# Moving layer-norm statistics, one convolution tap and one product between the engines in the first stage of a metaformer kernel

### What does this kernel compute?

```python
def _ln_c(v, eps=1e-6):                       # over the channels of each pixel
    m = jnp.mean(v, axis=1, keepdims=True)
    s = jnp.var(v, axis=1, keepdims=True)
    return (v - m) / jnp.sqrt(s + eps)
...
xh = jnp.transpose(x, (0, 2, 3, 1)).reshape(n, L, c)
v = (xh @ vp_w.T + vp_b).reshape(n, h, w, c)                       # values
om_in = jnp.transpose(x.reshape(n, h, w, c), (0, 3, 1, 2))         # turned rows
dw = conv3x3_depthwise(om_in, dw_w) + dw_b
om = (omf @ om_w.T + om_b)...                                      # omf: dw as (n, L, c)
offset, mask = om[..., :2 * P], om[..., 2 * P:3 * P]               # P = 9 taps, 8 groups
out = _dcn_core(v, offset, mask)              # bilinear samples of v, weighted by mask
```

### What was edited?

- Statistics: the two TensorE matmul groups for mean and variance, VectorE's subtraction of the mean from `X` and ScalarE's square of `X` go. A new stage TURN, one step ahead of VALUE, transposes the raw `X` into `psX`; ScalarE sums each turned row (`SUM`) and the squares of its deviations (`SSQ`) with accumulating activations, four of 256 columns each. VectorE makes the negative mean `NM` and the bias `NB` from them (4 columns each), and ScalarE's eviction to `XL` scales by the reciprocal deviation and adds `NB`.
- Values: once at the start the mean over the input channels is taken out of `vp_sb`, so the values are made from raw `X`, two tiles at a time, `psVal` having half its size.
- The third tap goes from VectorE to TensorE: 12 convolution passes per step on VectorE, three taps per half on TensorE.
- `MTX`, with the small addition into `room`, goes from VectorE to GpSimd, behind the three `RM` of the step.

```diff
-    PE_TAPS = (0, 1)
+    PE_TAPS = (0, 1, 2)
...
-        SQ = sb("SQ", [P, KC, N])
+        JUNK = sb("JUNK", [P, 2, NT, C], BF16)
+        SUM = sb("SUM", [P, NT])
+        SSQ = sb("SSQ", [P, NT])
+        NM = sb("NM", [P, NT])
+        NB = sb("p1_NB", [P, 2, NT])
...
-        psM = ps("psM", [P, N])
-        psV = psM[:, :NT]
-        psVal = ps("psVal", [P, NT, C])
+        psX = ps("psX", [P, NT, C])
+        psVal = ps("psVal", [P, 2, C])
...
-        def turned_into(i):
-            return psK[:].rearrange("p h (t c) -> p (h t) c", c=C) if isinstance(i, int) and i == 0 else psVal[:]
+        def turned_into(n, c):
+
+            if isinstance(n, int) and n == 0 and c % 2:
+                return psK[:].rearrange("p h (t c) -> p (h t) c", c=C)
+            return psX[:]
...
-                    reach(sp, turned, q - 1)
+                    reach(sp, v_mm, 2 * (q - 1))
...
-                    act.wait_ge(var_done, q + 1)
-                    reach(act, rstd_done, q)
-                    nc.scalar.activation(STD[:], psV, ACT.Sqrt, bias=eps[:]).then_inc(std_done, 1)
...
-                for n, c, q, par in stage(i, e, s, SPLIT):
-                    act.wait_ge(tr_mm, q + 1)
-                    reach(act, ks_st[c % 2], stores(n, c, 16))
-                    nc.scalar.activation(by_place(KB[:, c % 2, 0]), in_rows(psK[:]), ACT.Copy).then_inc(ks_high, 1)
-                offsets(i, e, s, 1)
                 for n, c, q, par in stage(i, e, s, VALUE):
-                    act.wait_ge(turned, q + 1)
-                    act.wait_ge(rstd_done, q + 1)
+                    act.wait_ge(nb_done, q + 1)
                     if not isinstance(n, int) or n >= 2:
                         act.wait_ge(dw_step, (n - 1) * (NCH * DWN))
                     for t in range(NT):
                         dst = XL[:, par, t % KC, 1:1 + H, 1:1 + W].rearrange("p y (k m) -> p y k m", m=XM)
                         last = nc.scalar.activation(dst[:, :, :, LR * c + t // KC],
-                                                    turned_into(i)[:, t].rearrange("p (y k) -> p y k", y=H), ACT.Copy,
+                                                    turned_into(n, c)[:, t].rearrange("p (y k) -> p y k", y=H),
+                                                    ACT.Identity, bias=NB[:, c % 2, t:t + 1],
                                                     scale=RSTD[:, c % 2, t:t + 1])
                     last.then_inc(xl_done, 1)
-                for n, c, q, par in stage(i, e, s, NORM):
-                    act.wait_ge(sub_done, q + 1)
-                    reach(act, var_done, q)
-                    nc.scalar.activation(SQ[:], X[:, c % 2], ACT.Square).then_inc(sq_done, 1)
+                for n, c, q, par in stage(i, e, s, SPLIT):
+                    act.wait_ge(tr_mm, q + 1)
+                    reach(act, ks_st[c % 2], stores(n, c, 16))
+                    nc.scalar.activation(by_place(KB[:, c % 2, 0]), in_rows(psK[:]), ACT.Copy).then_inc(ks_high, 1)
+                for n, c, q, par in stage(i, e, s, TURN):
+                    act.wait_ge(turned, q + 1)
+                    for t in range(NT):
+                        last = nc.scalar.activation(JUNK[:, 0, t], turned_into(n, c)[:, t], ACT.Copy, accum_out=SUM[:, t:t + 1])
+                    last.then_inc(row_sum, 1)
+                offsets(i, e, s, 1)
+                for n, c, q, par in stage(i, e, s, TURN):
+                    act.wait_ge(neg_mean, q + 1)
+                    for t in range(NT):
+                        last = nc.scalar.activation(JUNK[:, 1, t], turned_into(n, c)[:, t], ACT.Square, bias=NM[:, t:t + 1],
+                                                    accum_out=SSQ[:, t:t + 1])
+                    last.then_inc(row_ssq, 1)
+                    act.wait_ge(row_ssq, q + 1)
+                    reach(act, rstd_done, q)
+                    nc.scalar.activation(STD[:], SSQ[:], ACT.Sqrt, bias=eps[:], scale=1.0 / C).then_inc(std_done, 1)
...
+                    pool.wait_ge(tent_done, q + 1)
+                    reach(pool, rm_done, 3 * q)
+                    reach(pool, k_first, q)
+                    reach(pool, mtx_done, q)
+                    mask = OMS[:, c % 2].rearrange("p t (g o) -> p (t g) o", g=G)[:, :, 2 * PT:3 * PT] \
+                        .unsqueeze(2).broadcast_to([P, TG, 3, PT])
+                    tx = TENT[:, c % 2, :, :, 0::2].rearrange("p i t q -> p t i q")
+                    nc.gpsimd.tensor_tensor(room[:, 0:1], room[:, 0:1], OUT[:, c % 2:c % 2 + 1], ALU.add)
+                    nc.gpsimd.tensor_tensor(MTX[:], mask, tx, ALU.mult).then_inc(mtx_done, 1)
...
+            for h in range(KC):
+                last = nc.tensor.matmul(psX[:, 0], mean_w[:], vp_sb[:, h], start=(h == 0), stop=(h == KC - 1))
+            last.then_inc(vp_mm, 1)
...
-            def step(i, e, s):
+            def value(i, e, s, r):
                 for n, c, q, par in stage(i, e, s, VALUE):
-                    pe.wait_ge(sq_done, q + 1)
-                    for t in range(NT):
+                    reach(pe, v_ready, 2 * q + r)
+                    for t in range(2 * r, 2 * r + 2):
                         for h in range(KC):
-                            last = nc.tensor.matmul(psV[:, t:t + 1], SQ[:, h, P * t:P * (t + 1)], mean_w[:, 0:1],
-                                                    start=(h == 0), stop=(h == KC - 1))
-                    last.then_inc(var_done, 1)
-                    reach(pe, v_ready if isinstance(q, int) and q <= NCH else xl_done, q)
-                    for t in range(NT):
-                        for h in range(KC):
-                            last = nc.tensor.matmul(psVal[:, t], X[:, c % 2, h, P * t:P * (t + 1)], vp_sb[:, h],
+                            last = nc.tensor.matmul(psVal[:, t % 2], X[:, c % 2, h, P * t:P * (t + 1)], vp_sb[:, h],
                                                     start=(h == 0), stop=(h == KC - 1))
                     last.then_inc(v_mm, 1)
-                for n, c, q, par in stage(i, e, s, NORM):
-                    pe.wait_ge(x_in[c % 2], stores(n, c, 16) + 16)
-                    reach(pe, std_done, q)
-                    for h in range(KC):
-                        last = nc.tensor.matmul(psM[:], mean_w[:], X[:, c % 2, h], start=(h == 0), stop=(h == KC - 1))
-                    last.then_inc(mean_done, 1)
+
+            def step(i, e, s):
+                value(i, e, s, 0)
                 offsets(i, e, s, 0)
+                value(i, e, s, 1)
...
-                offsets(i, e, s, 1)
...
+            dve.wait_ge(vp_mm, 1)
+            for h in range(KC):
+                nc.vector.tensor_tensor(vp_sb[:, h], vp_sb[:, h], psX[:, 0], ALU.subtract).then_inc(vp_done, 1)
...
+                    if t % 2 == 0:
+                        dve.wait_ge(v_mm, 2 * q + t // 2 + 1)
                     if t == 0:
-                        dve.wait_ge(v_mm, q + 1)
-                        dve.wait_ge(rstd_done, q + 1)
                         reach(dve, v_st[c % 2], stores(n, c, 32))
-                    ins = nc.vector.scalar_tensor_tensor(VS[:, c % 2, t], psVal[:, t], RSTD[:, c % 2, t:t + 1],
+                    ins = nc.vector.scalar_tensor_tensor(VS[:, c % 2, t], psVal[:, t % 2], RSTD[:, c % 2, t:t + 1],
                                                          vpb_bc[:], ALU.mult, ALU.add)
-                    if t == NT - 1:
+                    if t % 2:
                         ins.then_inc(v_ready, 1)
...
-            def weights(i, e, s):
-                for n, c, q, par in stage(i, e, s, WEIGHTS):
-                    dve.wait_ge(tent_done, q + 1)
-                    reach(dve, rm_done, 3 * q)
-                    mask = OMS[:, c % 2].rearrange("p t (g o) -> p (t g) o", g=G)[:, :, 2 * PT:3 * PT] \
-                        .unsqueeze(2).broadcast_to([P, TG, 3, PT])
-                    tx = TENT[:, c % 2, :, :, 0::2].rearrange("p i t q -> p t i q")
-                    nc.vector.tensor_tensor(room[:, 0:1], room[:, 0:1], OUT[:, c % 2:c % 2 + 1], ALU.add)
-                    nc.vector.tensor_tensor(MTX[:], mask, tx, ALU.mult).then_inc(mtx_done, 1)
-
             def step(i, e, s):
-                drain = isinstance(i, int) and i > B
-                if drain:
-                    weights(i, e, s)
                 for u in range(DWN):
                     conv(i, e, s, u)
-                    if u == 3:
+                    if u == 1:
                         for n, c, q, par in stage(i, e, s, VALUE):
                             dve.wait_ge(std_done, q + 1)
                             reach(dve, xl_done, q - 1)
                             nc.vector.reciprocal(RSTD[:, c % 2], STD[:]).then_inc(rstd_done, 1)
-                    if 5 <= u < 5 + NT:
-                        value(i, e, s, u - 5)
+                    if u == 2:
+                        for n, c, q, par in stage(i, e, s, VALUE):
+                            dve.wait_ge(rstd_done, q + 1)
```

(35 more changed lines are left out.)

### What did one profiled run look like?

One profiled execution on the slowest core, in us unless ns is written; L12 is line 12 of the kernel. 1 busy time (PEld: TensorE's weight loads), 2 busy tenths in 40 slices (PEclk: granted clock), 3 DMA queues, 4 the chain that ended last, 5 costly groups with the idle time before them and its releaser, 6 DMA issues. The chain is left out here.

```text
span 4889.3 us, 96481 instructions
## 1 busy us (share of the span) xinstructions
PE 3834.9 (78%) x33202; PEld 3201.9 (65%) x33202; DVE 2765.0 (57%) x5709; ACT 2152.3 (44%) x3576; POOL 1306.8 (27%) x1237
## 2 busy tenths in 40 slices
PE   7898889897446767666677669999999999996233
PEld 5666666665234555554666669999999999996222
DVE  1799999999623333333566655555555555553222
ACT  2355555554312222221222256666666666664222
POOL 0255554555501111111455500000000000002565
PEclk7999999998668777887555589999999999997555
DMA  3455555553267888886444444443443443434777
GB/s 108 133 162 161 168 169 165 166 163 121 69 183 216 223 220 222 223 222 192 133 138 140 140 149 142 139 156 135 141 154 134 150 146 135 158 136 129 246 246 244
DMA packets 526225, 803.75 MB, mean 164 GB/s; under 512 B 48282, under 2 KB 377852, under 8 KB 520820
## 3 DMA queue, kind: packets, MB, share of 16 engines
q1 hardware_dynamic: 418244, 497.19, 33.3%
q0 software_dynamic: 54000, 171.49, 10.7%
q10 hardware_dynamic: 53696, 131.29, 8.8%
HBM read 502.35 MB, written 297.47 MB: 164 GB/s over the span
## 5 line engine op out<-in xcount | busy, mean ns | idle before, releaser
L1545 DVE TENSOR_TENSOR h_split<-HM,h_split 128x512 fp32r<-128x512 f32 x568 | 386.8, 691 | 481.9 <-ACT h_split L1510 481.9
L1448 PE MATMUL psY<-w_split,h_split 128*128 128x256 f32 x2272 | 633.7, 279 | 0.0
L1449 PE MATMUL psY<-w_split,h_split 128*128 128x256 f32 x2272 | 627.7, 276 | 0.0
L1450 PE MATMUL psY<-w_split,h_split 128*128 128x256 f32 x2272 | 627.5, 276 | 0.0
L1528 ACT ACTIVATE HM<-psH,b_sb 128x512 f32<-128x512 f32 x568 | 390.6, 688 | 534.5 <-PE psH L1450 534.5
L442 DVE SCALAR_TENSOR_TENSOR psF<-XL,dw_sb,psF 128x512 f32<-128x512 f32 x768 | 547.3, 747 | 15.2 <-PE psF L404 14.0
L1435 POOL DMA_DIRECT2D ye<-Y x71 | 54.1, 762 | 1565.2 <-DVE Y L1572 1520.4
L1448 PE MATMUL psH<-x_split,w_split 128*128 128x512 f32 x1136 | 442.0, 389 | 8.1 <-DVE w_split L1545 8.1
L1450 PE MATMUL psH<-x_split,w_split 128*128 128x512 f32 x1136 | 448.1, 394 | 0.0
L1449 PE MATMUL psH<-x_split,w_split 128*128 128x512 f32 x1136 | 446.1, 393 | 0.0
L798 PE MATMUL psD<-A,V 120*32 120x48 f32 (+1 forms) x11264 | 202.1, 230 | 301.5 <-DMA V<-v_pad 189.0
(11 more groups left out here) (177 smaller groups left out, 7888.8 us busy)
## 6 DMA issues: line engine op xcount, KB each, us to landing
w_sb<-in_w SPq DMA_DIRECT2D x142, 1024.0 KB, 8.1
V<-v_pad SPq DMA_DIRECT2D x704, 120.0 KB
taps_t<-KB SPq DMA_DIRECT2D x64, 768.0 KB, 3.7
KT<-taps_t ACTq DMA_DIRECT2D x144, 288.0 KB, 6.9
xe<-zero ACTq DMA_DIRECT2D x40, 1024.0 KB
p_XR<-xe SPq DMA_DIRECT2D x71, 512.0 KB, 4.6
ye<-Y POOLq DMA_DIRECT2D x71, 512.0 KB, 4.4
X<-in_x SPq DMA_DIRECT2D x64, 512.0 KB, 5.1
```

What stands on the lines that cost most here:

```text
L1448: nc.tensor.matmul(out, a[0], b[0], start=start, stop=False)
L1449: nc.tensor.matmul(out, a[0], b[1], start=False, stop=False)
L1450: return nc.tensor.matmul(out, a[1], b[0], start=False, stop=stop)
L1545: return nc.vector.tensor_tensor(part, whole, high, ALU.subtract)
```

### How fast was the old version?

| | |
|---|---|
| measured time, median of 3 runs | 4902.97 us (4894.3 to 4904.24) |
| profiled execution, its own time | 4890.89 us |
| its span in the trace | 4889.3 us, mean granted TensorE clock 0.833 |

### What happened to the run time?

The edit cost 0.81% of the run time.

The changed kernel is slower: median 4935.76 us (4924.87 to 4944.39) against 4894.3 us of the kernel before on the same chip, a ratio of 1.0081, 95% interval 1.0054 to 1.0107. The forecast was 4847 us.

What follows compares the result with a forecast made beforehand. A loop through VectorE, ScalarE and GpSimd was taken to bound the steady steps, a serial chain the first image. Some 28 us plus some 31, less a few for new preparation, gave some 56 us, towards 4847 us (4808 to 4884).

Steps and rivals of the forecast that it cites:

- GpSimd's part is as long as before, with the product following behind its other three: Loop through three engines: GpSimd's lowest part, first product and three RM keep their length, MTX following behind RM.
- The loop sets the step, not VectorE's load; a step of about 17.8 us: Steady steps: the three-engine loop bounds them; 17.27 + 0.41 (value eviction) + 0.15 (NM) gives about 17.8 us, from 18.3.
- The steps without values gain nothing: Last 8 convolving steps, without normalisation and values: no gain on their 17.27 us, where the loop shows bare.
- The first image gains some 31 us from a shorter chain, 15.4 to 11.5 us a step: First image: serial preparation chain shortens from 15.4 to 11.5 us a step, 8 x 3.9 = some 31 us.
- Four accumulating passes, estimated at 2.7 us: First image's new chain on ScalarE: four accumulating passes counted at 2.7 us within the 11.5 us step.
- The strongest way to be slower was ScalarE arriving late with eight more passes: Steady steps: ScalarE reaches KS's middle part 1.5 us late, 56 us lost, near 4928 us; chance of slower 0.10.
- 28 were forecast: Steady steps: 0.5 us gained in each of 56 steps, some 28 us.

### Why was the prediction wrong?

**The main cause: the product of mask and horizontal tent, moved to GpSimd, runs beside VectorE's additions into the weights and stops one of them for 1.5 to 1.9 us in nearly every step.** The addition reads two operands in SBUF; in the trace it takes 1.93 us, or 2.32 in the steps without values, instead of 0.47 while GpSimd multiplies. It happens in 62 of the 64 chunks of 512 pixels, and each time the addition ends 0.33 or 0.34 us after the product; the 62 stalls add up to 95 us. The addition lies on the loop that sets the step (remainder on VectorE, its middle part on ScalarE, GpSimd's products, VectorE's additions, the next remainder), so the steady step went from 18.29 to 19.44 us. With the product kept on GpSimd and only held until the additions were done, the kernel took 4829 us; with it back on VectorE 4828 us; with only this product moved, and nothing else of the change, 5017 us, against 4888 us of the kernel before.

The Trainium skill, page "SBUF — State Buffer", section "Who interferes with whom", states this rule: a VectorE instruction with two SBUF inputs contends with a GpSimd instruction that reads SBUF, not with one that only writes. The traces agree at each point: the addition took 0.48 us beside a GpSimd memset, 2.32 us beside its product, and passes with one operand in PSUM took their usual 0.67 us beside GpSimd's other products.

Point by point:

- *GpSimd's part is as long as before, with the product following behind its other three*: this is the step that failed. The part was as long (5.8 us for the three), but behind them is just where VectorE's additions start, since they wait for those three. The forecast counted the product as free because GpSimd had time for it, and had no term for what it does to VectorE; the term measured 1.46 us in a steady step and 1.85 in a step without values. What the product needed was a time in which VectorE reads no two operands from SBUF.
- *The loop sets the step, not VectorE's load; a step of about 17.8 us*: right in the main. Without the collision the step measured 17.81 us with the product on VectorE and 17.95 us with it held on GpSimd, and VectorE with 1.2 us more work in a step was faster by 1.6 us per step than the changed kernel. VectorE waited for GpSimd's three products in 28 of 50 steps of the one and 32 of the other, though, and not in all: in the rest it had waited for the convolution taps on TensorE, and most of those steps were 0.1 to 0.3 us longer.
- *The steps without values gain nothing*: in the changed kernel they lost 1.86 us each, the slow addition's 1.85. Without the collision they took 17.29 and 17.44 us against 17.27, as forecast.
- *The first image gains some 31 us from a shorter chain, 15.4 to 11.5 us a step*: right in kind, too small. The step fell to 9.24 us, and the first convolution pass started 41 us earlier. Four accumulating passes, estimated at 2.7 us, took 1.56 us (sums) and 1.93 us (squares).
- *The strongest way to be slower was ScalarE arriving late with eight more passes*: it did not happen. ScalarE waited for the remainder before its middle part, 82 us in 41 steps. The time came out near the one given for that case (4928 us) for another reason.
- *Left out of the forecast*: the convolution taps on TensorE, for which VectorE waits, at a lower granted clock. Three taps took 5.4 us at full clock and 8.4 to 8.5 us at 0.63 or 0.64, in ten of 50 steps, and those ten took 21.6 us instead of 19.25. With the third tap back on VectorE two such steps were left and the kernel took 4919 us, 1.0067 of the kernel before against 1.0081: a second loss, too small for the measured times to separate (some 22 us by the steps of the two traces).

The forecast's sum was a gain of some 56 us, to 4847. Without the collision the kernel took 4828 to 4829 us, 59 us under the kernel before. That the totals agree so well is partly luck. By the traces, which are single runs, the first image gained 41 us with the product on VectorE and 43 us with it held on GpSimd, where 31 were forecast (the first convolution pass started at 100.6 and 98.6 us instead of 142.0); the steps from there to the last remainder gained 26 and 11 us, where 28 were forecast. With the product held, the two errors offset each other. What turned the sign is the one collision without a price, worth some 100 us: the ratio to the kernel before goes from 1.0081 to 0.987 without it.

### What carries over to other kernels?

Before work goes from VectorE to GpSimd, look not only at whether GpSimd is idle but at what VectorE does in that time: in these traces an instruction of it that read two operands from SBUF, and started while GpSimd was at an instruction that read SBUF, stood still until that was done, and where it lay on the path that set the step, it cost nearly its whole wait. Place such GpSimd work beside VectorE work that has an operand in PSUM, with a semaphore wait if program order alone does not do it. And ask first whether VectorE's load is what sets the time: here the product on GpSimd, even without the collision, gained nothing over the product on VectorE (4829 against 4828 us). In a trace, compare the duration of one instruction with its own siblings: a stall of this kind stands under busy time and under no wait.

### What did the runs show of the hardware that was not expected?

- The length of the stall follows GpSimd's instruction and not VectorE's. NB, VectorE's 4-column product of negative mean and reciprocal deviation, took 0.54 to 2.0 us in the changed kernel whenever it started while GpSimd was at a product or a subtraction, and ended 0.02 us after that; with GpSimd at neither it took 0.15 or 0.16 us. The 288-column addition took 1.80 to 2.47 us beside a product of some 2.17 us.
- What such a stall costs depends on the wait behind it. In the 20 steps of 19.25 us NB took some 0.6 us and VectorE then waited 1.9 to 2.0 us for GpSimd, so it cost nothing. In the ten steps of 21.6 us late convolution taps on TensorE made NB start behind the beginning of a GpSimd product; it took 1.9 to 2.0 us, and no wait for GpSimd followed. The waits for the taps are 3.0 us longer there than in the steps of 19.25, NB 1.3 us longer and the wait for GpSimd 1.9 to 2.0 us shorter, which makes the 2.3 us. So NB's stall is part of what these ten steps lose; what they would take without it was not tried.
- The stall goes to whichever comes second. GpSimd's product of 864 columns takes 2.16 us beside an addition that started after it, and 2.18 us without one; but GpSimd's one-column addition into a small buffer, started 0.07 us after an addition of VectorE, took 0.46 us, as long as that addition, where it takes 0.19 us alone.
- The step followed TensorE's granted clock in jumps. In the changed kernel bursts of three taps that took 6.8 to 7.1 us at 0.76 to 0.79 went with steps 0.2 us longer than those with bursts of 5.4 us at 1.00; bursts of 8.4 to 8.5 us at 0.63 or 0.64 went with steps 2.3 us longer. TensorE had been idle for 2.0 to 2.3 us ahead of the bursts at 1.00, for 2.2 to 4.4 us ahead of those at 0.76 to 0.79 and for 4.2 to 4.4 us ahead of the slowest; with the product held back, such slow bursts came behind 2.7 to 2.9 us as well, so the idle time ahead does not tell the clock by itself.
